# Two transformer layers: feed-forward loops unrolled by halves of the tokens, routing weights spread by DMA, layer-1 weights applied to the down product

**Profile.** One profiled execution on the slowest core, in us unless ns is written; L12 is line 12 of the kernel. 1 busy time (PEld: TensorE's weight loads), 2 busy tenths in 40 slices (PEclk: granted clock), 3 DMA queues, 4 the chain that ended last, 5 costly groups with the idle time before them and its releaser, 6 DMA issues.

```text
span 473.4 us, 8059 instructions
## 1 busy us (share of the span) xinstructions
PE 413.7 (87%) x2716; PEld 297.6 (63%) x2726; DVE 353.6 (75%) x608; ACT 241.6 (51%) x412; POOL 239.4 (51%) x215
## 2 busy tenths in 40 slices
PE   0799999999876999999866899975989999999995
PEld 0567776876564566666454688864766666666763
DVE  5586766673567788888667888866857898888884
ACT  3437666456244355455436534334566755666652
POOL 9233334233211566666300799983047656676661
PEclk9989999999867899999989899996799999999997
DMA  8200000000000011111002113002001111010001
GB/s 288 81 24 24 23 24 24 24 24 3 0 24 0 17 33 50 33 39 34 7 0 66 45 36 106 4 1 62 17 1 49 47 47 47 5 43 17 0 2 44
DMA packets 15328, 16.72 MB, mean 35 GB/s; under 512 B 2113, under 2 KB 12353, under 8 KB 15298
## 3 DMA queue, kind: packets, MB, share of 16 engines
q1 hardware_dynamic: 15298, 16.33, 11.7%
HBM read 11.86 MB, written 0.52 MB: 26 GB/s over the span
## 4 chain that ended last, share of the span: by engine, by line
PE 50%; DVE 16%; POOL 14%; issue 11%; ACT 5%; DMA 1%; POOLq 1%; DVEq 0%; another core or an unknown queue 0%; ACTq 0%
PE ps L1077 48%; POOL room L390 4%; POOL room L414 4%; DVE q_blk L1030 4%; POOL room L417 3%; POOL room L426 3%; DVE room L1024 2%; PE ps L1088 2%; DVE xn L703 1%; ACT room L453 1%; ACT rnd L453 1%; DMA resid<-x_dram 1%; ACT room L651 1%; DVE neg_max L784 1%; DVE stats L839 1%
## 5 line engine op out<-in xcount | busy, mean ns | idle before, releaser
L390 POOL TENSOR_TENSOR room<-room 128x512 f32<-128x512 f32 (+1 forms) x80 | 113.7, 1422 | 86.4 <-ACT room L584 49.0
L1077 PE MATMUL ps<-x_hi,exp_hi 128*128 128x512 f32 (+1 forms) x172 | 85.8, 499 | 4.2 <-DVE room L1024 3.0
L1077 PE MATMUL ps<-x_lo,exp_hi 128*128 128x512 f32 (+1 forms) x172 | 69.7, 405 | 0.0
L1077 PE MATMUL ps<-x_hi,exp_lo 128*128 128x512 f32 (+1 forms) x172 | 69.2, 402 | 0.0
L1030 DVE TENSOR_TENSOR q_blk<-room,q_blk 128x512 fp32r<-128x512 f32 (+1 forms) x54 | 66.4, 1230 | 3.2 <-ACT q_blk L453 3.1
L376 POOL TENSOR_TENSOR shift<-cst,neg_max 128x512 fp32r<-128x512 f32 x32 | 33.3, 1041 | 66.4 <-DVE neg_max L784 66.4
L453 ACT ACTIVATE room<-ps 128x512 f32<-128x512 f32 x56 | 33.2, 594 | 40.6 <-PE ps L1077 38.7
L1077 PE MATMUL ps<-q_blk 128*128 128x512 f32 (+1 forms) x162 | 48.5, 409 | 4.8 <-DVE q_blk L1030 4.4
L508 ACT ACTIVATE room<-ps 128x512 f32<-128x512 f32 x64 | 34.9, 596 | 34.2 <-PE ps L1077 34.0
L453 ACT ACTIVATE q_blk<-room 128x512 fp32r<-128x512 f32 (+1 forms) x54 | 34.0, 630 | 34.4 <-DVE room L1024 34.1
L1024 DVE TENSOR_TENSOR room<-room,ps 128x512 f32<-128x512 f32 (+1 forms) x54 | 36.5, 676 | 15.7 <-POOL room L390 14.6
(11 more groups left out here) (167 smaller groups left out, 804.9 us busy)
## 6 DMA issues: line engine op xcount, KB each, us to landing
exp_f<-experts_dram SPq DMA_DIRECT2D x9, 352.0 KB, 3.0
q_blk<-q_st SPq DMA_DIRECT2D x48, 64.0 KB, 2.0
exp_f<-experts_dram SPq DMA_DIRECT2D x16, 128.0 KB, 2.1
exp_d<-experts_dram SPq DMA_DIRECT2D x9, 192.0 KB, 2.9
room<-qk_w_dram SPq DMA_DIRECT2D x2, 512.0 KB, 6.4
exp_d<-experts_dram SPq DMA_DIRECT2D x16, 64.0 KB, 1.8
q_blk<-q_st SPq DMA_DIRECT2D x4, 192.0 KB, 3.4
resid<-x_dram SPq DMA_DIRECT2D x1, 512.0 KB, 4.2
```

What stands on the lines that cost most here:

```text
L390: pool.tensor_tensor(unit, unit, wbc[0:unit.shape[0], at, :], ALU.mult).then_inc(s["glw"], 1)
L1077: return pe.matmul(dst, lhs, rhs, start=start, stop=stop, skip_group_check=True)
```

**Timings so far.**

| | before |
|---|---|
| device time, median of 3 | 474.27 us (472.73 to 474.99) |
| profiled execution: its time and span | 473.4 us span; the chain, busy times and slices below are of it |
| PE busy | 413.7 us (87%) |
| DVE busy | 353.6 us (75%) |
| ACT busy | 241.6 us (51%) |
| POOL busy | 239.4 us (51%) |
| chain that ended last | PE 50%, DVE 16%, POOL 14%, issue 11%, ACT 5% |
| DMA | 16.72 MB, mean 35 GB/s |
| layer-0 expert loop | about 149 to 234 us |
| layer-1 expert loop | about 334 to 466 us |

**Reference program.**

```python
def _L0_ffn_ref(hidden_states, router_weight, router_bias, gate_up_proj, gate_up_bias, down_proj, down_bias):
    K_TOP, ALPHA, LIMIT = 4, 1.702, 7.0
    ...
    logits = jnp.einsum('bsh,eh->bse', hidden_states, router_weight) + router_bias
    scores = jax.nn.softmax(logits, axis=-1)
    topk_w, topk_i = jax.lax.top_k(scores, K_TOP)
    gu = jnp.einsum('bsh,ehn->bsen', hidden_states, gate_up_proj) + gate_up_bias
    gate = jnp.minimum(gu[..., :inter], LIMIT)
    up = jnp.clip(gu[..., inter:], -LIMIT, LIMIT)
    glu = gate * jax.nn.sigmoid(gate * ALPHA)
    activated = (up + 1.0) * glu
    down = jnp.einsum('bsek,ekh->bseh', activated, down_proj) + down_bias
    sel = jnp.take_along_axis(down, topk_i[..., None], axis=2)
    return jnp.sum(sel * topk_w[..., None], axis=2)

def _L1_ffn_ref(x, gate_w, base_wgu, base_wd, exp_wgu, exp_wd):
    def _swiglu_mlp(x, wgu, wd, inter):
        gu = x @ wgu
        return (jax.nn.silu(gu[:, :inter]) * gu[:, inter:]) @ wd
    ...
    out = _swiglu_mlp(xt, base_wgu, base_wd, I)
    probs = jax.nn.softmax(xt @ gate_w, axis=-1)
    topw, topi = jax.lax.top_k(probs, 2)
    topw = topw / jnp.sum(topw, axis=-1, keepdims=True)
    cw = jnp.zeros((T, E), x.dtype).at[jnp.arange(T)[:, None], topi].add(topw)
    for e in range(E):
        out = out + cw[:, e:e + 1] * _swiglu_mlp(xt, exp_wgu[e], exp_wd[e], I)
    ...

x = x + _L0_xattn_ref(_layernorm(x), ctx_1024, ...)
x = x + _L0_ffn_ref(_layernorm(x), ...)
x = x + _L1_xattn_ref(_layernorm(x), ctx_1024, ctx_1024, ...)
x = x + _L1_ffn_ref(_layernorm(x), ...)
```

**Change tried.** Both feed-forward loops are written out instruction by instruction, and go through all experts for the first half of the tokens and then for the second; the weights of an expert are fetched, and split into high and low parts, once for each half. In layer 0 four gate-up weight buffers are used instead of two. The token weights are transposed by one fp32 matmul, written to a DRAM tensor, and read back row by row with a DMA that spreads a row over the 128 partitions. In layer 0 ScalarE applies the sigmoid-gelu straight to PSUM with the bias, and copies the up part with its bias to SBUF; GpSimd clamps the up part; VectorE limits and weights the gate activation and multiplies the two. In layer 1 the activation has no weight: the down product of each expert has a PSUM bank of its own, VectorE multiplies it by the weights, and GpSimd adds it to the sum in SBUF; the low parts of gate-up and down weights are all made by GpSimd. Three bf16 parts of the token weights, the selector and the buffers for them are gone.

```diff
+        wbc0 = flat[:, 0:3 * HT].rearrange("p (s n) -> p s n", s=3)
+        glu0, up_s, up_c, act0 = (
+            flat[:, at * HT:(at + 2) * HT].rearrange("p (s n) -> p s n", s=2) for at in (3, 5, 7, 9))
+        glu1, act_f = (flat[:, at * HT:(at + 4) * HT].rearrange("p (s n) -> p s n", s=4) for at in (0, 4))
+        wbc1, tmp1 = (flat[:, at * HT:(at + 2) * HT].rearrange("p (s n) -> p s n", s=2) for at in (8, 10))
...
+        tokw = sb("tokw", [P, E0, B])
+        tokw_b = tokw[:].rearrange("p e b -> p b e")
+        wt_sb = sb("wt_sb", [P, P])
+        route_dram = [nc.dram_tensor(f"route{k}", (E0, T), F32).ap() for k in range(2)]
...
+        def gate_up0(sp, u):
+            sp.dma_start(exp_f4[:, u % 4, :], experts0[u % E0][:, 0:2 * F0]).then_inc(ffn[0][f"wdma{u % 4}"], 16)
+        def down0_w(sp, u):
+            sp.dma_start(exp_d2[:, u % 2, :], experts0[u % E0][:, 2 * F0:]).then_inc(ffn[0][f"ddma{u % 2}"], 16)
...
+        def routed(v):
+            half, e = divmod(v, E1 + 1)
+            return half * E1 + e - 1
+        def weight_row(sp, k, r, slots):
+            e_of = (E0, E1)[k]
+            half, e = divmod(r, e_of)
+            dst = (wbc0, wbc1)[k][:, r % slots, :]
+            src = route_dram[k][e:e + 1, half * HT:(half + 1) * HT].to_broadcast([P, HT])
+            sp.dma_start(dst, src).then_inc(ffn[k][f"wbd{r % slots}"], 16)
+        def route_out(sp, k):
+            sp.wait_ge(ffn[k]["wtc"], 1)
+            sp.dma_start(route_dram[k].rearrange("e (b t) -> (e b) t", b=B), wt_sb[:]).then_inc(ffn[k]["wtd"], 16)
+            sp.wait_ge(ffn[k]["wtd"], 16)
...
+            s = ffn[0]
+            sp.wait_ge(s["wlo"], 1)
+            gate_up0(sp, 4)
+            route_out(sp, 0)
+            for u in range(3):
+                weight_row(sp, 0, u, 3)
+            for u in range(U0):
+                if u + 5 < U0:
+                    sp.wait_ge(s["wlo"], u + 2)
+                    gate_up0(sp, u + 5)
+                if u + 3 < U0:
+                    sp.wait_ge(s["gw"], u + 1)
+                    weight_row(sp, 0, u + 3, 3)
+                if u + 2 < U0:
+                    sp.wait_ge(s["down"], u + 1)
+                    down0_w(sp, u + 2)
...
+            for v in range(U1):
+                if v + 2 < U1:
+                    sp.wait_ge(s["dlo"], v + 1)
+                    down1_w(sp, v + 2)
+                if v + 3 < U1:
+                    sp.wait_ge(s["wlo"], v + 2)
+                    gate_up1(sp, v + 3)
+                if v % (E1 + 1) and routed(v) + 2 < HALVES * E1:
+                    sp.wait_ge(s["post"], v + 1)
+                    weight_row(sp, 1, routed(v) + 2, 2)
...
+            def low_parts0(u):
+                pool.wait_ge(s["whi"], u + 1)
+                pool.tensor_tensor(exp_lo4[:, u % 4, :], exp_f4[:, u % 4, :], exp_hi4[:, u % 4, :].bitcast(F32),
+                                   ALU.subtract).then_inc(s["wlo"], 1)
+            for u in range(3):
+                low_parts0(u)
+            for u in range(U0):
+                pool.wait_ge(s["ups"], u + 1)
+                if u >= 2:
+                    pool.wait_ge(s["act"], u - 1)
+                pool.tensor_scalar(up_c[:, u % 2, :], up_s[:, u % 2, :], 1.0 + LIMIT, 1.0 - LIMIT, ALU.min,
+                                   ALU.max).then_inc(s["upc"], 1)
+                if u + 3 < U0:
+                    low_parts0(u + 3)
...
+            def low_parts1(v):
+                pool.wait_ge(s["whi"], v + 1)
+                pool.tensor_tensor(exp_lo[:, v % 2, :], exp_f[:, v % 2, :], exp_hi[:, v % 2, :].bitcast(F32),
+                                   ALU.subtract).then_inc(s["wlo"], 1)
+            def down_low1(v):
+                pool.wait_ge(s["dhi"], v + 1)
+                pool.tensor_tensor(down_lo[:, v % 2, 0:3 * D], exp_d[:, v % 2, :],
+                                   down_hi[:, v % 2, 0:3 * D].bitcast(F32), ALU.subtract).then_inc(s["dlo"], 1)
+            def accumulate1(v):
+                half, e = divmod(v, E1 + 1)
+                if e == 0:
+                    return
+                r = routed(v)
+                pool.wait_ge(s["post"], v + 1)
+                if r:
+                    pool.wait_ge(s["sum"], r)
+                cols = slice(half * HT, (half + 1) * HT)
+                pool.tensor_tensor(acc_sb[:, cols], acc_sb[:, cols], tmp1[:, r % 2, :], ALU.add).then_inc(s["sum"], 1)
+            low_parts1(0)
+            down_low1(0)
+            low_parts1(1)
+            down_low1(1)
+            for v in range(U1):
+                if v + 2 < U1:
+                    low_parts1(v + 2)
+                if v >= 1:
+                    accumulate1(v - 1)
+                if 2 <= v + 1 < U1:
+                    down_low1(v + 1)
+            accumulate1(U1 - 1)
...
+                copy(wt_sb[:], ps[:, 5, 0:P]).then_inc(s["wtc"], 1)
...
+            def high_parts0(u):
+                act.wait_ge(s[f"wdma{u % 4}"], 16 * (u // 4 + 1))
+                copy(exp_hi4[:, u % 4, :], exp_f4[:, u % 4, :]).then_inc(s["whi"], 1)
+            for u in range(3):
+                high_parts0(u)
...
+            def acc_copy0(half):
+                act.wait_ge(s["down"], (half + 1) * E0)
+                copy(acc_sb[:, half * HT:(half + 1) * HT], ps[:, 6 + half, :]).then_inc(s["acc"], 1)
+            for u in range(U0):
+                e = u % E0
+                act.wait_ge(s["gu"], 2 * u + 1)
+                if u >= 2:
+                    act.wait_ge(s["act"], u - 1)
+                act.activation(glu0[:, u % 2, :], ps[:, u % 2, :], ACT.Gelu_apprx_sigmoid,
+                               bias=biases[:, 0, e:e + 1]).then_inc(s["glu"], 1)
+                act.wait_ge(s["gu"], 2 * u + 2)
+                if u >= 2:
+                    act.wait_ge(s["upc"], u - 1)
+                act.activation(up_s[:, u % 2, :], ps[:, 2 + u % 2, :], ACT.Identity,
+                               bias=up_b[:, e:e + 1]).then_inc(s["ups"], 1)
+                if u == 1:
+                    turned_weights(s)
+                if u + 3 < U0:
+                    high_parts0(u + 3)
+                if u == E0 + 2:
+                    acc_copy0(0)
             act.preload_act_table(ACT.Sqrt)
-            acc_copy(s)
+            acc_copy0(1)
...
+            def high_parts1(v):
+                act.wait_ge(s[f"wdma{v % 2}"], 16 * (v // 2 + 1))
+                copy(exp_hi[:, v % 2, :], exp_f[:, v % 2, :]).then_inc(s["whi"], 1)
+            def down_high1(v):
+                act.wait_ge(s[f"ddma{v % 2}"], 16 * (v // 2 + 1))
+                copy(down_hi[:, v % 2, 0:3 * D], exp_d[:, v % 2, :]).then_inc(s["dhi"], 1)
+            def silu(n):
+                m = CH1[n % 3][1]
+                act.wait_ge(s["gu"], 2 * n + 1)
+                if n >= 4:
+                    act.wait_ge(s["act"], n - 3)
+                act.activation(glu1[0:m, n % 4, :], ps[0:m, n % 2, :], ACT.Silu).then_inc(s["glu"], 1)
+            def act_high(n):
+                m = CH1[n % 3][1]
+                act.wait_ge(s["act"], n + 1)
+                copy(act_hi[0:m, n % 4, :], act_f[0:m, n % 4, :]).then_inc(s["ahi"], 1)
+            high_parts1(0)
...
+            high_parts1(1)
+            silu(0)
+            silu(1)
+            down_high1(1)
+            for n in range(SUBS1):
+                act_high(n)
+                if n + 2 < SUBS1:
+                    silu(n + 2)
+                if n == 2:
+                    turned_weights(s)
+                w, c = divmod(n + 2, 3)
+                if c == 0 and w >= 1 and w + 1 < U1:
+                    act.wait_ge(s["gu"], 6 * w)
+                    high_parts1(w + 1)
+                w, c = divmod(n - 2, 3)
+                if c == 0 and w >= 1 and w + 1 < U1:
+                    act.wait_ge(s["down"], w)
+                    down_high1(w + 1)
...
+                final = tokw_b[:, :, 0:e]
+                if k == 0:
+                    dve.tensor_tensor(final, sc[:, :, 0:e], kept[:, :, 0:e], ALU.subtract).then_inc(s["wp"], 1)
+                else:
+                    chain.step(dve.tensor_tensor(final, sc[:, :, 0:e], kept[:, :, 0:e], ALU.subtract))
+                    chain.sync()
+                    chain.step(dve.tensor_reduce(rmax[:], final, AX_X, ALU.add))
                     chain.sync()
                     chain.step(dve.reciprocal(rmax[:], rmax[:]))
                     chain.sync()
-                    chain.step(dve.tensor_tensor(tokw[:, :, 0:e], tokw[:, :, 0:e],
-                                                 rmax[:].unsqueeze(2).to_broadcast([P, B, e]), ALU.mult))
-                    chain.sync()
+                    dve.tensor_tensor(final, final, rmax[:].unsqueeze(2).to_broadcast([P, B, e]),
+                                      ALU.mult).then_inc(s["wp"], 1)
...
+            for u in range(U0):
+                dve.wait_ge(s["glu"], u + 1)
+                dve.wait_ge(s[f"wbd{u % 3}"], 16 * (u // 3 + 1))
```

(180 more changed lines are left out.)

352 lines of the change are left out of this document (30 added, 322 removed).

**Forecast.** The prediction took VectorE-GpSimd turn-taking to bound layer 0 (2.7 us a unit) and, narrowly, layer 1 (6.4 us per three chunks against TensorE's 6.0). Terms +6 + 1 - 12 + 1 = -4 gave 470 us, range 458 to 483.

**Outcome.** The kernel now needs 4.6% less time.

The changed kernel is faster: 456.8 us median (451.05 to 459.39, 4 runs) against 474.63 us (4 runs) of the kernel before; ratio 0.9539, 95% interval 0.9481 to 0.9598, or 21.9 us of 474.63. The forecast was 470 us, in a range from 458 to 483 us: the direction was right, the gain is about five times as large as forecast, and the time lies just under the range. The ratio rests on the two executions of 454.5 and 451.1 us (granted clocks 0.940 and 0.955); the other two, the profiled one of 459.1 us among them, ran at 0.934 and are left out, so the profile's spans add up to less than the ratio.

A forecast was written before the change was run, and what follows sets the result against it.

The forecast's parts named there:

- Layer-1 chunk from 2.41 to 2.18 us, 12 us less: Layer-1 loop: GpSimd's multiply leaves the silu-to-bank-release chain; 2.18 us a chunk with some friction, 53 x 0.23 = 12 us less.
- Layer 0, TensorE would allow 2.26 us a unit without the spreading product: Layer-0 loop: without the 0.22 us spreading product TensorE could turn every 2.26 us, 32 times, 7 us less.
- Layer 0, turn-taking stretches the unit to 2.7 us, 6 us more: Layer-0 loop: VectorE and GpSimd operations in turns sum to 2.7 us per unit, 0.2 above 2.48; 32 units lose about 6 us.
- Routing weights through DRAM, 1 us more: Routing weights: the DRAM trip replaces a three-part split and two copies of similar length; 1 us added.
- Last product weighted and added, 1 us more: End of layer 1: the last down product must now be weighted and added, 1 us more.
- The strongest way to the other side: Turn-taking and per-half-expert fetches stretch the layer-0 unit to 3.0 us (+17), layer 1 gives back only 8: about 484 us.

**Why the prediction was right in direction and too small.**

The main cause of the measured outcome is in layer 1: GpSimd's multiply by the routing weights no longer stands between the silu and the VectorE product that frees a PSUM bank. A chunk of inner features (from one silu to the next) took 2.41 us on average; now it takes 2.09 us in steady state, and TensorE waits for nobody. With that part of the change alone (and the loops written out, which by itself gave a ratio of 0.9993) the kernel took 461.6 us against 474.8, ratio 0.9715: 13 of the 21.9 us. With GpSimd made at least as busy as before by 34 multiplies that nothing waits for (87.6 us busy from 345 to 460 us, against 75.7), it took 464.0 us, so about 10 of the 13 us belong to the place in the path and about 3, a rough figure, to the turns that GpSimd and VectorE take.

The other large part is layer 0, where the two engines were forecast to cost 6 us and the loop took 6.0 us less. A unit below is one half-expert: one expert for one half of the tokens.

Step by step:

- **Layer-1 chunk from 2.41 to 2.18 us, 12 us less.** Right in that the multiply left the path; in size partly luck. The mean is 2.16 us in the profile of the changed kernel (13 us less) and 2.12 us in that of the kernel that has one more layer-0 product and is otherwise the same, at a higher granted clock (15 us less). But the prediction took GpSimd and VectorE in turns for the limit, 6.4 us for three chunks, and the limit is TensorE: 2.09 us a chunk, while the turns are as long as before (a low part of the activation still takes 1.18 us, median) and cost it nothing. What brings the mean near the forecast is a stall of about 4 us at the start of the loop that was not foreseen: TensorE stands idle 3.56 us because the fourth gate-up block has not landed, and then runs a while at its lower clock.
- **Layer 0, TensorE would allow 2.26 us a unit without the spreading product.** Right: TensorE's down products are 2.27 us apart over 18 units, before the turns hold it back. With a product of the same size put back they are 2.48 us apart and the kernel was slower by 3.6 us, a rough figure.
- **Layer 0, turn-taking stretches the unit to 2.7 us, 6 us more.** This is the step that failed, and it turned the sign of the layer-0 term. That the two engines take turns was right: with the clamp done twice the unit went from 2.34 to 3.01 us. But the prediction added four whole durations (0.68, 0.68, 0.73 and an estimated 0.6 for the clamp). The estimate was called half of 1.39 us, which is 0.7; the clamp takes 0.61 us in the trace, so the slip did no harm. An operation that is already waiting when its turn comes adds 0.13 to 0.14 us less than its duration alone: 0.60 for 0.73, 0.55 for 0.69, 0.47 for 0.61. Three of the four do, and the round is 2.35 us. From first to last activation layer 0 took 6.0 us less, where 6 us more had been forecast. Of these, 27 steady units give 3.8 us (2.34 for 2.48); most of the rest is the start, where the second activation follows the first after 1.4 us (154.64, 156.04) instead of 5.0 (153.9, 158.9).
- **Routing weights through DRAM, 1 us more.** Too small: from the first gate product to the first activation the changed kernel takes 12.5 us (142.15 to 154.64), the one before 10.8 (143.15 to 153.9), so 1.7 us more.
- **Last product weighted and added, 1 us more.** It does not show in the total: from the last silu to the end of the span the two need 10.6 and 11.0 us.

The corrected sum for layer 0 is -6.0 + 1.7 = -4.3 us. The two profiled spans differ by 16.2 us: 1.0 less up to the first layer-0 product, 4.3 less in layer 0, 2.5 more from its last activation to the first silu (104.6 us for 102.1), 13.0 less in layer 1 and 0.4 less behind it. The ratio gives 21.9 us. The profile of the changed kernel has a mean granted clock of 0.934; in that of the kernel with the product put back, at 0.951, the stretch between the two loops takes 102.3 us and the silus of layer 1 take 112.2 us, not 114.5, which is 4.6 us less together. So about 1 us is left, within the spread of the runs (451 to 459 us). The 1.0 us ahead of layer 0 is not shown to be the change's: that product starts at 141.8 to 144.7 us in the profiles of the kernels tried.

The strongest way to the other side, a layer-0 unit of 3.0 us, needs one more GpSimd operation than the change has: with the clamp done twice it came out at 3.01 us and the kernel at 473.1 us, and not at 484, as layer 1 kept its gain (2.16 us a chunk).

**What to carry to other kernels.**

Ask first where an operation stands. A GpSimd operation between a PSUM result and the operation that frees its bank cost TensorE time here though no engine was full; a like amount of work beside the path cost about a quarter as much. A weight per token may go behind the down product, where it is one operation for an expert instead of one for each chunk.

When two engines take turns, do not add durations: take the round from ends in a timeline, or, for operations like these, count about 0.14 us less for each that already waits beside the other engine. One that follows its own engine's operation adds all of its duration (0.67 us for the second clamp). And give both bounds: here TensorE (2.26 us) and turn-taking (2.34 us) were only 0.08 us apart, and both below the 2.48 us of before, so an estimate of the turns 0.35 us too high changed the sign.

**What the runs showed of the hardware that was not expected.**

- A blocked operation shows its waiting as duration, with no idle time before it: VectorE's 0.69 us operation is 1.23 us long, GpSimd's 0.73 us one 1.24 us, while the round of four grows only by what is left of each. The Trainium skill, page "Perfetto Trace Analysis", section "GPSIMD Engine Instruction", advises to time GpSimd instructions by the start-to-start spacing of consecutive ones and not by the reported duration; here the spacing from one low part to the next, 2.34 us (198.19 to 200.53), gave the round, and the four durations of the steady state (0.69, 1.24, 1.23 and 0.94) sum to 4.1 us.
- A single-input GpSimd operation takes its turn against VectorE's two-input operations too: the clamp is 0.61 us at its shortest and 0.94 us beside them, and a second one lengthened the unit by 0.67 us.
- Moving from 35 to 82 GB/s on average (16.7 to 37.6 MB) did not slow TensorE in the steady layer-1 loop: the DMAs that spread a row of weights over the partitions landed in 3.7 us (median), and it had no waits between 356 and 448 us. In the layer-0 loop (160 to 228 us) VectorE waited 3.2 us in all for such rows.
- TensorE's clock did not fall every time after the same idle time: after 3.56 us idle the granted clock was 0.50 from 350 to 356 us in one kernel, after 3.03 us idle at the same place it stayed at 1.00 in the other. Matmuls of 128x512 start every 0.43 us at the lower level and every 0.23 at the upper.
